# Moving the second query-key projection of an attention step behind the first part of the values product

### Which function is being tuned?

```python
def _L0_attn_ref(x, W_in, b_in, W_out, b_out):
    N_HEADS, D_K, NEG = 8, 64, 1000000000.0
    B, L, C = x.shape
    H, Dk = (N_HEADS, D_K)
    qkv = (x @ W_in + b_in).reshape(B, L, H, 3 * Dk)
    q, k, v = jnp.split(qkv, 3, axis=-1)
    attn = jnp.einsum('bihd,bjhd->bijh', q, k) * Dk ** (-0.5)
    mask = jnp.tril(jnp.ones((L, L), dtype=x.dtype))[None, :, :, None]
    attn = jax.nn.softmax(attn * mask - NEG * (1.0 - mask), axis=2)
    res = jnp.einsum('bijh,bjhd->bihd', attn, v).reshape(B, L, H * Dk)
    return res @ W_out + b_out + x
```

### Which lines change?

On TensorE, the second half of the projection moves from behind the first row product to behind the first part of the values product (query tiles 0 to 4). On ScalarE, the high part of that half moves from ahead of the first exponential to between the second and the third, behind the wait for the third score chunk. On VectorE, the low part of that half moves from ahead of the third maximum to behind it. No work is added or taken away.

```diff
             def exp_head(n):
 
                 if n + 2 < HEADS:
-                    for c in range(2):
-                        high_parts(n + 2, c)
+                    high_parts(n + 2, 0)
                 for c, (half, i, first, width) in enumerate(s_chunks):
                     if c == 0 and n == 1:
                         act.wait_ge(base_ready, 2)
@@
                         act.wait_ge(pv_done, n - 1)
                     act.wait_ge(scores_done, n * NS + c + 1)
                     before = max(FAST - width, 0)
+                    if c == 2 and n + 2 < HEADS:
+                        high_parts(n + 2, 1)
                     act.activation(probs(n, c), st[c % 2][:, before:before + width], ACT.Exp, scale=DK ** -0.5).then_inc(probs_ready, 1)
@@
                     maxima(n + 1, 1, 2)
                 if n + 2 < HEADS:
                     low_parts(n + 2, 0)
+                if n + 1 < HEADS:
+                    maxima(n + 1, 2, 3)
                 if n + 2 < HEADS:
                     low_parts(n + 2, 1)
                 if n + 1 < HEADS:
-                    maxima(n + 1, 2, 6)
+                    maxima(n + 1, 3, 6)
                     max_rows(n + 1, 0)
                     maxima(n + 1, 6, NM)
@@
                 if n + 2 < HEADS:
                     project(n + 2, 0)
                 rows(0)
-                if n + 2 < HEADS:
-                    project(n + 2, 1)
                 scores(n, 0)
                 rows(1)
                 scores(n, 1)
                 weighed(0, 5)
+                if n + 2 < HEADS:
+                    project(n + 2, 1)
                 for c in range(2, NS):
                     rows(c)
                     scores(n, c)
```

### What did one profiled run look like?

How to read it: one execution, slowest core, us unless ns; L and a number is a source line. 1 busy time by engine, 2 the same in 40 slices (tenths; PEclk the granted TensorE clock), 3 DMA queues, 4 the chain that set the end, 5 groups by cost and what they waited for, 6 DMA issues and landing times.

```text
span 663.5 us, 14285 instructions
## 1 busy us (share of the span) xinstructions
PE 595.5 (90%) x5525; PEld 506.1 (76%) x5525; DVE 327.2 (49%) x1026; ACT 266.3 (40%) x490; POOL 150.2 (23%) x230
## 2 busy tenths in 40 slices
PE   3377899999999999889786999999949999999997
PEld 2355687888887877779575888888846898999997
DVE  2446677777777777613856222122389342222222
ACT  2144645544545454434432444443106444333331
POOL 9970122121212111130125111121022100111110
PEclk9869799999999999999997999999977999999999
DMA  5225455544455546000000111201100001010101
GB/s 172 68 67 132 96 122 131 135 107 96 101 125 134 130 96 158 5 18 1 1 0 1 33 32 35 60 33 33 33 0 1 1 1 33 33 33 32 63 16 33
DMA packets 26986, 39.82 MB, mean 60 GB/s; under 512 B 5081, under 2 KB 18145, under 8 KB 26882
## 3 DMA queue, kind: packets, MB, share of 16 engines
q1 hardware_dynamic: 26932, 39.07, 23.8%
HBM read 12.84 MB, written 1.05 MB: 21 GB/s over the span
## 4 chain that ended last, share of the span: by engine, by line
PE 80%; DVE 10%; POOL 6%; ACT 2%; issue 1%; DVEq 0%; POOLq 0%; ACTq 0%
PE bank L1333 19%; PE bank L1206 11%; PE bank L1110 8%; PE bank L1112 7%; PE bank L1111 7%; PE bank L1165 7%; PE bank L1191 6%; PE bank L1192 5%; PE bank L1472 4%; POOL arena_r L503 4%; DVE ln L795 1%; PE bank L1282 1%; POOL rstd L529 1%; DVE stats L784 1%; PE bank L1175 1%
## 5 line engine op out<-in xcount | busy, mean ns | idle before, releaser
L1333 PEld LDWEIGHTS bank<-w,arena 128*128 128x128 f32 (+1 forms) x1088 | 135.9, 187 | 19.4 <-DVE arena L987 6.3
L1333 PE MATMUL bank<-w,arena 128*128 128x128 f32 (+1 forms) x1088 | 144.9, 278 | 6.4 <-DVE arena L987 5.7
L720 ACT ACTIVATE arena<-bank,b 128x512 f32<-128x512 f32 (+2 forms) x96 | 51.2, 545 | 73.3 <-PE bank L1112 73.3
L835 DVE CUSTOM_DVE_ANT_0 arena<-bank,arena 128x128 f32<-128x128 f32 (+3 forms) x128 | 62.8, 490 | 34.2 <-PE bank L1165 21.0
L1165 PE MATMUL bank<-arena_r 128*128 128x512 f32 (+1 forms) x192 | 77.6, 405 | 2.3 <-DVE max_part L837 1.3
L677 ACT ACTIVATE arena<-bank 128x512 f32<-128x512 f32 (+3 forms) x120 | 55.0, 469 | 46.3 <-PE bank L1192 44.6
L1191 PE MATMUL bank<-arena_r 128*128 128x512 f32 x192 | 70.6, 368 | 1.6 <-ACT arena L677 0.7
L987 DVE SCALAR_TENSOR_TENSOR arena<-bank,wsel_f,arena 128x128 f32<-128x128 f32 (+1 forms) x72 | 25.1, 349 | 89.0 <-PE bank L1333 88.6
L1192 PE MATMUL bank<-arena_r 128*128 128x512 f32 x192 | 67.6, 352 | 0.0
L720 ACT ACTIVATE arena<-bank 128x512 f32<-128x512 f32 x64 | 38.2, 597 | 62.2 <-PE bank L1112 61.3
L987 DVE SCALAR_TENSOR_TENSOR arena<-bank,wsel_g,arena 128x128 f32<-128x128 f32 x64 | 22.4, 351 | 79.1 <-PE bank L1333 79.1
(11 more groups left out here) (199 smaller groups left out, 1085.3 us busy)
## 6 DMA issues: line engine op xcount, KB each, us to landing
arena_r<-arena SPq DMA_DIRECT2D x80, 256.0 KB, 4.5
arena_r<-qk_lo SPq DMA_DIRECT2D x16, 256.0 KB, 5.4
w<-in_w_f SPq DMA_DIRECT2D x16, 256.0 KB, 3.0
w<-in_w_g SPq DMA_DIRECT2D x16, 256.0 KB, 2.9
inverse<-in_inverse SPq DMA_DIRECT2D x1, 896.0 KB
fwd_pair<-in_fwd_pair SPq DMA_DIRECT2D x1, 768.0 KB
w_head<-in_w_qk SPq DMA_DIRECT2D x8, 64.0 KB, 4.8
hidden<-h SPq DMA_DIRECT2D x1, 512.0 KB, 3.2
```

Of the source, the lines that this page charges most:

```text
L720: act.activation(to, bank[UP_BANK[layer][g % len(UP_BANK[layer])]][:, 0:n], ACT.Gelu, **bias).then_inc(hidden_ready[layer], 1)
L835: dve.tensor_tensor_reduce(masked_rows[:, 0:width], sm[m % 2][:, 0:width], mask_w[:, HALF - width:], 1.0, -3.0e38, ALU.add, ALU.max, to).t ...
L1333: mm = pe.matmul(bank[2 + k % RING[layer]][0:rows, 0:D], hid[:, c, P * t:P * t + rows], w2[i][:, c, :], start=(c == 0), stop=(c == FC - 1))
```

### How long did it take before?

| | before |
|---|---|
| median of 3 runs | 665.07 us (664.85 to 665.87) |
| the profiled execution | 665.37 us, span 663.5 us |
| TensorE matmul busy | 595.5 us (90%) |
| VectorE busy | 327.2 us (49%) |
| ScalarE busy | 266.3 us (40%) |
| chain that ended last | TensorE 80%, VectorE 10%, GpSimd 6%, ScalarE 2% |

### What was expected?

The prediction took the chain of waits to lie almost wholly on TensorE, over sixteen steps of about 14.1 us. 0.55 + 1.0, about 1.6 us in 14 steps, gave 22 us over 665: 687 us, range 676 to 694.

### Faster or slower?

The kernel now needs 2.8% more time.

| | before | after |
|---|---|---|
| median | 664.99 us (4 runs, 664.85 to 665.87) | 683.50 us (4 runs, 682.17 to 685.22) |
| ratio after to before | | 1.0277, 95% interval 1.0251 to 1.0303 |
| the profiled execution | 665.37 us, span 663.5 us | 682.95 us, span 681.1 us |
| TensorE matmul busy | 595.5 us (90%) | 602.6 us (88%) |
| chain that ended last | TensorE 80%, VectorE 10%, ScalarE 2% | TensorE 71%, VectorE 15%, ScalarE 3% |

The change made the kernel slower by 18.5 us.

What follows compares the result with a forecast made beforehand.

Steps and rivals of the forecast that it cites:

- the projection's 0.69 us at the head of a step would hardly come back: TensorE ahead of the values product: at most 0.2 us return, 0.69 us paid in full behind it, about +0.55 us a step.
- the copies would add about 1.0 us between the third and the sixth row product: Third exponential's possible start to sixth row product: high part, low part, fourth maximum in a row, 2.26 us instead of 1.22.
- both pairs of copies had lain under the values product before: Old kernel: ScalarE's two high parts (1.50 us) and VectorE's two low parts (1.41 us) lay in the values product's shadow.
- the sum: Per attention step that projects: 0.55 us at the head plus 1.0 us from the copies, about 1.6 us.
- nothing behind would give the delay back: After the sixth row product: the copies' added 1.0 us stays, as TensorE is full again.
- the later hand-over to the transfers costs nothing: Transfers to the next head leave some 4 us later, but its first row product is most of a step away; nothing counted.
- the count: The loss of about 1.6 us was taken for all 14 steps that project, 22 us.

### Why was the prediction right?

The forecast was slower, 687 us, and the kernel took 683.5 us. The main cause of the 18.5 us: in each of twelve full attention steps (one step for each pair of head and sequence) TensorE has the same products and needs 1.45 us longer for them, 15.58 us and not 14.13. About 0.92 us of it is the place of the two copies of the second projection, ScalarE's high part and VectorE's low part, which now stand in the chain that releases the row products (the products whose maxima VectorE takes). About 0.54 us is the place of the projection on TensorE: it left a gap ahead of the values product that stays, and is paid again behind it. With the projection put back and the copies moved out of that chain the kernel took 666.75 us, against 666.54 us of before.

- That the projection's 0.69 us at the head of a step would hardly come back, because VectorE's division holds the values product, was right. The values product started 2.52 us after the head of the step instead of 2.70. With the projection alone behind the values product, and the copies out of the way, the kernel took 671.42 us and the step 14.67 us, 0.54 over before; forecast were 0.55. Two places show that it is VectorE's list that holds. In the second step, whose values product has no division to wait for, it started 0.70 us earlier, and that step lost 0.90 us instead of 1.45. In the kernel before, in a step without any projection, it started 2.52 us after the head as well, behind a wait of 0.24 us for the division. In one detail the reading was off: in the full steps of the kernel before the values product did not wait for the division, which had ended 0.33 us earlier (237.98 and 238.31); TensorE came straight from the products ahead. The division became the hold once the projection was gone.
- That the copies would add about 1.0 us between the third and the sixth row product was right, a little large. With the projection put back and the copies left at their new places the kernel took 678.26 us and the step 15.05 us, 0.92 over before. The trace of the changed kernel has it link by link: high part at 255.21, low part at 255.93, fourth maximum at 256.59, sixth row product at 257.34. From the first to the last of these it is 2.13 us; forecast were 2.26, against 1.22 before from the start of the third exponential. VectorE took its list in order: the fourth row product had started at 255.00 and was done by 255.40, but its maximum stood behind a low part that waited for ScalarE. Taking only the low part out of the chain gave back 0.60 us a step. That both pairs of copies had lain under the values product before was only half so: ScalarE's had ended at 238.17, ahead of it, and only VectorE's lay under it; the sum does not depend on that.
- The Trainium skill, page "Perfetto Trace Analysis", section "Tensor Engine Instruction (MATMUL, LD_WEIGHTS)", says of ScalarE, VectorE and GpSimd that they are strict first-in-first-out queues. The trace agrees for VectorE: it sat idle for 0.39 us ahead of that low part while the fourth maximum's input was there.
- That nothing behind would give the delay back was right: from the sixth row product to the end of the step it was 7.97 us before and after.
- That the later hand-over to the transfers costs nothing was right for this change: TensorE waits for no transfer in these steps. It was closer than thought, though: with the copies moved a little further back TensorE waited 2.2 us for transfers, in six steps.
- What was mis-sized is the count, and a little the sum. 1.6 us were counted for each of 14 steps, 22 us. The sum is 1.45 us, in twelve steps: 17.3 us. The second step lost 0.90 us, and the first one, which has no values product, even became 1.77 us shorter (15.03 to 13.26 us).

In the first step ScalarE loads a table ahead of the first exponential, for 1.28 us, and before the change both copies stood ahead of that load. ScalarE's timeline, before and then after:

```profile
69.11 1.28 ACT L677 ACT_TABLE_LOAD   x1
```

```profile
67.77 1.28 ACT L678 ACT_TABLE_LOAD   x1
```

The first exponential began 5.31 us after the head of the step before (70.40 from 65.09) and 3.82 us after it now (69.07 from 65.25). In all five kernels that were measured with the second copy moved it began 3.78 to 3.97 us after the head, and the first step took 12.84 to 13.42 us, with the projection at either place: so it is the copies' order that goes with it. How much of the 1.77 us is the clock stays open: in the first step the granted clock of TensorE had a mean of 0.69 before and 0.89 after, as the windows of the two kernels show (us, busy us by engine, clock, DMA):

```profile
65.20:80.10 14.90, 13.16 (x44) 9.95 (x44) 9.44 (x25) 8.36 (x15) 2.34 (x8) 0.69 0.50 114
```

```profile
65.20:78.50 13.30, 11.10 (x44) 7.97 (x44) 9.46 (x25) 8.14 (x15) 2.30 (x8) 0.89 0.54 122
```

About 1.0 us of the difference lies behind the attention steps and isn't explained; that part of the program is the same, and it varied by 2.3 us between the profiles of the six kernels.

### What carries over to other kernels?

Work that stands in a gap costs little there (here 0.18 of 0.69 us): before moving it, ask what ends the wait that follows, for if it is another engine's chain the gap stays, and the work is paid again elsewhere. A step that lacks the work, as the last ones of a pipeline may, shows in the old trace what its removal gives back. A copy moved between a bank's filling and its release lengthens the loop of that bank, on every engine that it passes: two copies of 0.69 and 0.75 us cost 0.92 us a step here. Put it behind the last operation that another engine is waiting for. In a software pipeline count the first steps by themselves: one without a predecessor has other waits, and can gain where the full steps lose.

### What did the hardware show beyond expectation?

In the first step TensorE's products of 512 columns at first ran start to start in 0.43 us, those of later steps in 0.23 us (the levels of 1.2 and 2.4 GHz). In the 5.1 us ahead of that step TensorE had been busy for 1.68 us in the kernel before (1.67 of 5.2 us in the changed one). In the kernel before the lower level lasted until about 74.4 us, in the changed kernel until about 67.9 us, though both had begun the step within 0.2 us of each other. In the kernel before the products had paused for 0.66 us ahead of 71.05 us, waiting for the first exponential; in the changed kernel they ran without such a pause until the clock rose. Whether that is what released it sooner was not tried.
